# Silu as one ScalarE function in the expert stage of a graph layer with routed experts

**Profiler page.** The page is one execution under the profiler, slowest core; times in us unless marked ns, Lnnn a source line. Parts: engine busy times, 40 slices in busy tenths (PEclk is TensorE's granted clock), DMA queues, the critical chain, the costliest instruction groups (busy, mean ns, idle before and its releaser), DMA issues. The chain is left out here.

```text
span 1310.5 us, 23588 instructions
## 1 busy us (share of the span) xinstructions
PE 1148.1 (88%) x6486; PEld 974.3 (74%) x6486; DVE 968.3 (74%) x2293; ACT 550.6 (42%) x1421; POOL 828.0 (63%) x1013
## 2 busy tenths in 40 slices
PE   5887799999979899799998999819999999999997
PEld 3676678777767777687787877718888888888885
DVE  5573788888838987977877877616777777777776
ACT  2332333333325655555555655403334333343342
POOL 3752776777655787777788788853555555455553
PEclk9888899999999999899998988859999999999998
DMA  9999667676667756755666565112333333333200
GB/s 312 347 375 335 142 155 178 148 175 158 144 140 252 224 183 193 205 163 193 190 177 216 183 203 184 67 40 88 114 119 121 118 120 121 117 119 117 76 20 2
DMA packets 106812, 213.97 MB, mean 163 GB/s; under 512 B 19394, under 2 KB 24514, under 8 KB 106688
## 3 DMA queue, kind: packets, MB, share of 16 engines
q1 hardware_dynamic: 77792, 149.66, 35.5%
q0 software_dynamic: 28896, 62.79, 18.6%
HBM read 126.65 MB, written 99.91 MB: 173 GB/s over the span
## 5 line engine op out<-in xcount | busy, mean ns | idle before, releaser
L1343 PE MATMUL bank<-w_hi,xT_hi 128*128 128x512 f32 x632 | 268.9, 425 | 17.6 <-DVE gate_in L994 11.9
L1343 PE MATMUL bank<-w_lo,xT_hi 128*128 128x512 f32 x632 | 258.1, 408 | 0.0
L1343 PE MATMUL bank<-w_hi,xT_lo 128*128 128x512 f32 x632 | 257.9, 408 | 0.0
L744 POOL DMA_INDIRECT out_rows<-page_out,row_of x106 | 107.5, 1014 | 182.1 <-DVE page_out L1321 163.7
L1496 PE MATMUL bank<-wV_parts,pageT_hi 128*128 x848 | 212.7, 341 | 1.9 <-DVE pageT_lo L939 1.8
L1498 PE MATMUL bank<-wV_parts,pageT_lo 128*128 x848 | 189.5, 223 | 0.0
L1498 PEld LDWEIGHTS bank<-wV_parts,pageT_lo 128*128 128x128 f32 x848 | 164.2, 194 | 0.0
L1496 PEld LDWEIGHTS bank<-wV_parts,pageT_hi 128*128 128x128 f32 x848 | 161.5, 190 | 2.7 <-issue 2.7
L1343 PEld LDWEIGHTS bank<-w_hi,xT_hi 128*128 128x128 f32 x632 | 125.9, 199 | 46.8 <-DVE gate_in L994 13.5
L1343 PEld LDWEIGHTS bank<-w_hi,xT_lo 128*128 128x128 f32 x632 | 125.6, 199 | 29.0
L1343 PEld LDWEIGHTS bank<-w_lo,xT_hi 128*128 128x128 f32 x632 | 126.1, 200 | 24.4 <-issue 0.5
(11 more groups left out here) (182 smaller groups left out, 2811.9 us busy)
## 6 DMA issues: line engine op xcount, KB each, us to landing
agg<-b_all SPq DMA_DIRECT2D x20, 1024.0 KB, 6.3
xT_in<-in_xT SPq DMA_DIRECT2D x79, 256.0 KB, 3.2
x_in<-in_x SPq DMA_DIRECT2D x79, 256.0 KB, 3.0
agg_in<-agg SPq DMA_DIRECT2D x79, 256.0 KB, 4.4
x_rows<-x SPq DMA_DIRECT2D x79, 256.0 KB, 6.2
lead_rows<-base_gate SPq DMA_DIRECT2D x29, 512.0 KB, 4.0
lead_in<-lead_rows SPq DMA_DIRECT2D x29, 512.0 KB, 5.9
slots<-page_meta SPq DMA_DIRECT2D x1, 4480.0 KB, 25.4
```

The costliest lines, as they stand in the source:

```text
L744: pool.indirect_dma_start(out=out, out_offset=bass.IndirectOffsetOnAxis(ap=row_of[:, s:s + 1], axis=0), in_=page_out[s % 3][:, :], in_offs ...
L1343: last = nc.tensor.matmul(ps, a[:, c, :], b[:, c, :], start=n == 0, stop=n == len(terms) - 1)
```

**Starting point.**

- time, median of 3 (lowest to highest): 1314.19 us (1313.08 to 1316.95)
- profiled execution, its time: 1312.21 us
- profiled execution, its span: 1310.5 us
- TensorE busy: 1148.1 us, 88%
- VectorE busy: 968.3 us, 74%
- GpSimd busy: 828.0 us, 63%
- ScalarE busy: 550.6 us, 42%
- stretch 1100 to 1150 us (pages): TensorE, VectorE, ScalarE busy: 46.49, 38.22, 20.09 us of 50

**Computes.**

```python
gate_logits = einsum('bsd,de->bse', x, Wg)           # x is layernorm(rows); 8 experts
topv, topi = top_k(gate_logits, 2)
w = softmax(topv, axis=-1)
gw = sum(w[..., None] * one_hot(topi, 8), axis=-2)   # the share of each expert
for e in range(8):
    h = silu(einsum('bsd,df->bsf', x, W[e])) * einsum('bsd,df->bsf', x, V[e])   # f = 64
    y = y + gw[..., e:e+1] * einsum('bsf,fd->bsd', h, W2[e])
rows = rows + y
```

**Modification.** With r the 1/std of a row, u and v its products with W and V, and g an expert's share, `h` is g · silu(r u) · (r v). Before, ScalarE made sigmoid(r u), VectorE multiplied it by u and r² (`rs_squared`), and then, in one instruction for each expert, by v and g. Now ScalarE makes silu(r u) straight from `z`, and VectorE multiplies it by v and g·r, in the two instructions that it had. The products g·r (`scaled`) are made once for all pages, where r² was.

```diff
-        rs_squared = sb("rs_squared", [P, PAGES], F32, paged)
+        scaled = sb("scaled", [P, 2, PAGES], F32, paged)
...
-        sig = [sb(f"sig{i}", [P, 2, FE], F32, paged) for i in range(2)]
...
-            def sigmoid(s):
+            def silu_of(s):
                 if s < PAGES:
                     act_e.wait_ge(z_rdy, s + 1)
-                    after(act_e, silu_rdy, s - 1)
-                    nc.scalar.activation(sig[s % 2][:, :, :], z[s % 2][:, :, 0:FE],
-                                         ACT.Sigmoid, scale=tables[:, 1, s:s + 1]).then_inc(sig_rdy, 1)
+                    after(act_e, h_rdy, 2 * (s - 1))
+                    nc.scalar.activation(silu[s % 2][:, :, :], z[s % 2][:, :, 0:FE],
+                                         ACT.Silu, scale=tables[:, 1, s:s + 1]).then_inc(silu_rdy, 1)
...
-            nc.vector.tensor_tensor(rs_squared[:, :], tables[:, 1, :], tables[:, 1, :], ALU.mult).then_inc(squared_rdy, 1)
+            nc.vector.tensor_tensor(scaled[:, :, :], tables[:, 2:4, :],
+                                    tables[:, 1, :].unsqueeze(1).to_broadcast([P, 2, PAGES]),
+                                    ALU.mult).then_inc(scaled_rdy, 1)
...
-                    dve.wait_ge(sig_rdy, s + 1)
-                    nc.vector.scalar_tensor_tensor(silu[q][:, :, :], z[q][:, :, 0:FE], rs_squared[:, s:s + 1],
-                                                   sig[q][:, :, :], ALU.mult, ALU.mult).then_inc(silu_rdy, 1)
                     after(dve, hT_ps, s - 1)
                     dve.wait_ge(silu_rdy, s + 1)
                     for e in range(2):
                         nc.vector.scalar_tensor_tensor(
                             h[q][:, e, :, :], z[q][:, e, FE:].unsqueeze(1).to_broadcast([P, 2, FE]),
-                            tables[:, 2 + e, s:s + 1], silu[q][:, e, :].unsqueeze(1).to_broadcast([P, 2, FE]),
+                            scaled[:, e, s:s + 1], silu[q][:, e, :].unsqueeze(1).to_broadcast([P, 2, FE]),
                             ALU.mult, ALU.mult).then_inc(h_rdy, 1)
```

More of the change, by code:

```diff
@@ L338, in gnn_experts_kernel @@
         row_rdy = sem("row_rdy")
-        squared_rdy = sem("squared_rdy")
+        scaled_rdy = sem("scaled_rdy")
         page_ld = [sem(f"page_ld{i}") for i in range(PAGE_RING)]
@@ L347, in gnn_experts_kernel @@
         z_rdy = sem("z_rdy")
-        sig_rdy = sem("sig_rdy")
         silu_rdy = sem("silu_rdy")
@@ L927, in _ @@
             hidden_low(0)
-            sigmoid(0)
+            silu_of(0)
             for s in range(PAGES):
@@ L931, in _ @@
                 hidden_low(s + 1)
-                sigmoid(s + 1)
+                silu_of(s + 1)
                 hT_high(s)
@@ L1322, in residual @@
                                         ALU.add).then_inc(out_rdy, 1)
-            dve.wait_ge(squared_rdy, 1)
+            dve.wait_ge(scaled_rdy, 1)
             page_low(0)
```

**Outcome.** Faster: a run takes 3.0% less time than it did.

The changed kernel takes 1274.76 us (median of four runs, 1273.08 to 1278.42), where the kernel before takes 1314.54 us in the same comparison: a ratio of 0.9699, with a 95% interval from 0.9674 to 0.9725. The profiled execution took 1273.08 us, with a span of 1271.3 us.

A forecast was written before the change was run, and what follows sets the result against it. VectorE and ScalarE set the 3.92 us page; without VectorE's product TensorE becomes the bound. 106 pages x 0.31 us is 33 us, so 1314 less 33 gives 1281 us, between 1268 and 1294.

The forecast's parts named there:

- one excursion to ScalarE: In each page, after hidden_sum, VectorE sits idle 0.74 us until ScalarE has done the sigmoid and the copy of hT.
- 0.46 us a page: Stage of pages: from the start of VectorE's product (1234.81) to that of h (1235.27), claimed to leave each 3.92 us period.
- the prediction's stretch: TensorE's page once its wait for h is taken away: 3.92 less 0.24 to 0.36, some 3.56 to 3.68 us.
- I take 0.31 us a page: Gain assumed for each of the stage's 106 pages, with TensorE becoming the bound: 33 us in all.
- register loads that no row prices: TensorE's loads of the pair of experts; some of its wait for h may hide them; no size given.
- the 3.46 us that the prediction worked out for it: Period that VectorE alone would allow in the stage of pages, once its product is gone from the chain.
- The way to the other side: ScalarE reloads tables twice a page, 1.28 us each: period 6.03 us, about 1538 us; held unlikely, chance of slower 0.06.

**Why the prediction was right, and which term was off.**

The prediction forecast 1281 us, between 1268 and 1294; the kernel measured 1274.76. The main cause of the gain is that VectorE's product of z and the sigmoid left the chain of operations that set the pace of a page: the page fell from 3.911 to 3.519 us, 0.392 us in each of 105 periods, or 41 us.

**What bounded the kernel before.** The prediction said that VectorE, with one excursion to ScalarE, set the pace of a page at 3.92 us, and that TensorE only waited. That was right. With one of the four second-layer matmuls of a page left out of the kernel before, the time didn't move (ratio 1.0003, 0.9982 to 1.0024), and TensorE's waits for h grew from 28.5 to 45.8 us in 74 pages.

**What the change takes away.** It said that VectorE's product takes 0.46 us a page out of that chain and that ScalarE's function, at an unchanged 402 ns, adds nothing. Both held: with a VectorE product of the same size put back in the changed kernel, ScalarE's silu untouched, the gain was gone (1312.63 us, ratio 1.0022, page 3.905 us). Silu takes 402 ns in the trace. The 0.46 us have two parts: with the product put back but nobody waiting for it, the kernel took 1291.93 us (ratio 0.9885, page 3.709 us), because h then starts 0.27 us after the product instead of 0.45. The Trainium skill, in "VectorE: DVE Perf Modes", section "The DRAIN you can't avoid", says that a next operation that is not held starts before the one ahead has drained; the trace agrees, with a start 0.27 us into a row of 0.35. The same section says, of a chain of eight copies, timed with a semaphore after each and with one after the last only, that "the semaphore costs nothing extra here". This pair of runs measures otherwise for a product that the next operation waits for: the wait is worth 0.18 us from start to start, and 3.905 against 3.709 us a page.

**Where the gain stops.** It said that not all of the 0.46 us would be won, since TensorE becomes the bound, at 3.56 to 3.68 us a page. That the gain would stop short was right: the page fell by 0.392 us, and TensorE's wait for h vanished from the list of waits. The page that was left, 3.519 us, is shorter than the prediction's stretch, and TensorE isn't the only bound, as told below. How far the product's cost hangs on what else is on the chain, two more kernels show. Both leave out VectorE's operation on the low part of the transposed h (hT_low) and its wait, which shortens VectorE's chain. With the product they took 1275.26 us and 3.552 us a page, without it 1266.33 us and 3.471. Off the longest chain the product still costs 0.08 us a page, but no longer 0.392.

**The step that was off** is the term "I take 0.31 us a page". It is a choice between one page's rows, 0.24 us by the matmuls and 0.36 us by the weight loads, of which a part might hide register loads that no row prices. Measured, it is (410.7 - 369.5) / 105 = 0.392 us. The term was a fifth too small, some 9 us over the stage, and the width of the range took that up; the kernel came out 6 us under the forecast, as the stage also started 2.8 us later. The mean of TensorE's wait for h, 28.5 / 74 = 0.39 us by its weight loads, would have given 106 x 0.39 = 41 us and 1273 us. In this case the weight loads were the row to take: by the matmuls it was only 18.4 us in 65 pages, and the end of a matmul is modelled, so the idle time behind it can come out too short. The register loads did stick out, but in the changed kernel only 0.12 us, on average, lay between the starts of the last first-layer product and the transpose of h.

**How near the limits lie.** "TensorE is the bound" is too simple for the changed kernel. Relieving TensorE by one matmul of 0.23 us a page brought 0.07 us (page 3.450, ratio 0.9649). Relieving VectorE of hT_low brought 0.05 us (3.471, 0.9653). Both together brought 0.15 us (3.370, 0.9574). Loading the pair of experts into TensorE's registers once instead of for each page brought 0.07 us (3.445, 0.9624) and made the pages even, with TensorE taking h up 0.06 us after it was done.

The distances between 940 and 1240 us, without the shorter pages at the ends of the stage, put this more sharply. The changed kernel takes 3.543 us a page there. With one matmul less it takes 3.470 and with the pair loaded once 3.468, and in both the starts of VectorE's h are even, 3.46 to 3.49 us apart from the 5th to the 95th percentile: this is VectorE's chain, at the 3.46 us that the prediction worked out for it. In the changed kernel itself no two starts of h are closer than 3.46 us, while without hT_low 32 of 86 are. There, where VectorE has time to spare, TensorE's own sequence takes 3.496. So in the changed kernel VectorE's chain at 3.47 us and TensorE's sequence at about 3.50 stand side by side. That the two together come to 3.54 because TensorE's distance across its register loads varies from page to page is a reading that fits these numbers and isn't shown by itself. Not shown either: why that distance varies, by which wait VectorE's chain holds TensorE in the kernel with one matmul less, although h is done some 0.7 us before it is used, and what the product's last 0.08 us a page are.

**The way to the other side** was that silu's table might not hold the copy, so that ScalarE would reload twice a page. It didn't happen: the trace has one table load in the stage, of 1283 ns, ahead of the first silu, and 105 pages without one. The Trainium skill, in "ScalarE: Activation LUTs", section "Table sets: the hidden batching unit", says that cheap functions such as the copy appear in every set; the trace agrees. The one load, which the kernel before didn't have, shows that silu isn't in the table that served the sigmoid and the copy. The load delayed the first silu by about 0.8 us and not by its whole length, as some 0.49 us of it fell into the time of silu's usual wait for z. One reload a stage is a small price, and the prediction left it out.

**What to carry to other kernels.**

To price the removal of an operation, take its start-to-start distance to the next one on its engine, wait included (0.46 us here, where the operation's own row says 0.35), and cap it with the mean wait of the engine that comes next, over the whole stage and not from one page. By TensorE's weight loads that mean was 0.39 us here, and 0.392 were won. When the two are that near, the engines end up side by side: 0.43 us of work and a 0.74 us wait taken from VectorE bought only 0.05 us more, and one matmul of 0.23 us bought 0.07.

To see which of two engines sets the pace when the list of waits names none, look at how even their starts are. With one matmul less in the changed kernel, VectorE's h came every 3.46 to 3.49 us and TensorE's transposes every 3.28 to 3.60: the even one set the pace, though the view of the chain of waits put 98% on TensorE.

**What the hardware showed that was not expected.**

A VectorE product of 128x128 elements shows 0.35 us in its row, but the next operation starts 0.27 us after it when it doesn't wait for the result, and 0.45 us after it when it does (changed kernel with the product put back, without and with the wait: 3.709 and 3.905 us a page).

TensorE's loads of two registers a page cost time of their own, though h is done some 0.7 us before its transpose begins: in the changed kernel with these loads gone and all other work left as it is, the page took 3.445 instead of 3.519 us, and the 5th to 95th percentile of page times shrank from 3.41 to 3.70 us to 3.46 to 3.47 us. The fewer matmuls there are, the more the loads show: in the changed kernel without hT_low, where VectorE doesn't hold TensorE up, the distance across them was 0.09 us, and 0.19 us with one matmul less a page.
